# Where the value products of an attention loop stand in TensorE's order of work: four heads at a time, or both halves together

### What does this kernel compute?

```python
# B = 8 batches, d_model = 128, n = 256 positions, H = 16 heads of HD = 8
q = rope(proj(Wq, bq, layernorm(x))); k = rope(proj(Wk, bk, ctx)); v = proj(Wv, bv, ctx)
scores = jnp.einsum('bdhn,bdhm->bhnm', q, k) / np.float32(np.sqrt(HD))
prob = jax.nn.softmax(scores, axis=-1)
x = jnp.einsum('bhnm,bdhm->bdhn', prob, v)
out = jnp.einsum('oi,bin->bon', Wm, x.reshape(b, d_model, n)) + bm[None, :, None]
```

### Which lines change?

Nothing is computed otherwise. Of two turns, the first no longer has a half of the value products, and the second has both halves, one after the other, between its two `smax`.

```diff
                     scores(G)
                     if q:
                         smax(q.pop(0))
-                    if G >= 2:
-                        values(G // 2 - 1, g % 2)
+                    if G >= 2 and g % 2 == 1:
+                        values(G // 2 - 1, 0)
+                        values(G // 2 - 1, 1)
                     for _ in range(2 if G < RISE else 1):
                         if q:
                             smax(q.pop(0))
```

### What did one profiled run look like?

How to read it: one execution, slowest core, us unless ns; L and a number is a source line. 1 busy time by engine, 2 the same in 40 slices (tenths; PEclk the granted TensorE clock), 3 DMA queues, 4 the chain that set the end, 5 groups by cost and what they waited for, 6 DMA issues and landing times. The chain is left out here.

```text
span 467.5 us, 7501 instructions
## 1 busy us (share of the span) xinstructions
PE 410.8 (88%) x2821; PEld 267.4 (57%) x2821; DVE 285.2 (61%) x630; ACT 156.5 (33%) x282; POOL 110.4 (24%) x213
## 2 busy tenths in 40 slices
PE   0389995597978998899999788999999998899995
PEld 0377884564634565488886544555555544565553
DVE  1767999669636664515348788898888624241312
ACT  1322130111013475400110137667777783212110
POOL 0676889500312220002210010112221132100000
PEclk9778998569599998999999879999999999899999
DMA  6694225620146799260470234323430000000101
GB/s 195 198 286 129 67 58 153 185 89 0 31 117 199 227 241 228 69 182 0 110 168 0 63 77 94 91 65 103 105 96 12 4 1 1 0 2 0 46 0 45
DMA packets 38675, 43.67 MB, mean 93 GB/s; under 512 B 4928, under 2 KB 35044, under 8 KB 38628
## 3 DMA queue, kind: packets, MB, share of 16 engines
q1 hardware_dynamic: 36072, 40.77, 32.1%
q0 software_dynamic: 800, 2.10, 1.6%
q10 hardware_dynamic: 1768, 0.33, 0.4%
HBM read 36.65 MB, written 6.34 MB: 92 GB/s over the span
## 5 line engine op out<-in xcount | busy, mean ns | idle before, releaser
L1475 DVE TENSOR_REDUCE MX<-PS 128x2 f32<-128x512 f32 x128 | 84.5, 686 | 13.3 <-PE PS L1001 13.0
L697 ACT ACTIVATE R<-PS 128x1024 f32<-128x1024 f32 x64 | 65.4, 1023 | 39.6 <-PE PS L1059 39.3
L1032 PE MATMUL PS<-R 128*128 128x256 bf16 x384 | 47.5, 277 | 0.0
L440 POOL TENSOR_TENSOR RSB<-RSA,MH 128x2 f32<-128x2 f32 (+2 forms) x20 | 14.2, 712 | 121.4 <-DVE RSA L1253 73.6
L1074 PE MATMUL PS<-R 128*32 128x256 f32 x512 | 41.1, 394 | 1.4 <-ACT R L707 1.0
L1001 PE MATMUL PS<-R 72*128 72x256 bf16 x192 | 38.6, 285 | 3.9 <-DVE MX L1475 3.9
L1032 PEld LDWEIGHTS PS<-R 128*128 128x128 bf16 x384 | 38.0, 99 | 6.0
L1215 PE MATMUL PS<-WG,R 128*128 128x256 f32 x128 | 32.9, 403 | 1.3 <-DVE R L1642 1.2
L1642 DVE TENSOR_TENSOR R<-PS,R 128x512 f32<-128x512 f32 x16 | 11.0, 690 | 35.7 <-ACT R L764 35.7
L521 POOL DMA_INDIRECT R<-rows_d,IX x16 | 15.3, 957 | 66.1 <-PE PS L938 32.6
L1178 PE MATMUL PS<-CTX,WG 128*128 128x512 f32 x64 | 30.7, 602 | 0.0
(11 more groups left out here) (236 smaller groups left out, 738.7 us busy)
## 6 DMA issues: line engine op xcount, KB each, us to landing
WG<-in_L_ffn_w_gate_up_dram SPq DMA_DIRECT2D x12, 704.0 KB
R<-kparts_d SPq DMA_DIRECT2D x48, 96.0 KB
WD<-in_L_ffn_w_down_dram SPq DMA_DIRECT2D x12, 352.0 KB
R<-qparts_d SPq DMA_DIRECT2D x36, 96.0 KB
R<-in_L_ffn_w_gate_up_dram SPq DMA_DIRECT2D x4, 704.0 KB, 6.0
R<-kpad_d SPq DMA_DIRECT2D x1, 2048.0 KB, 8.1
kparts_d<-SA SPq DMA_DIRECT2D x8, 192.0 KB, 2.2
qparts_d<-WD SPq DMA_DIRECT2D x4, 384.0 KB, 3.8
```

The source lines that it names most:

```text
L697: act.activation(PX[:, G % 4].rearrange("p h m n -> p (h m n)"), PS[:, 2 * (G % 2):2 * (G % 2) + 2, :].rearrange("p a n -> p (a n)"), ACT. ...
L1032: last = pe.matmul(o, OHT[:, k, b * P:b * P + P], Y[:, k, s, :], start=False, stop=(k == KT0 - 1 and s == 2))
L1475: dve.tensor_reduce(MX[:, H % NH, :], PS[:, 4 + H % 2, :].rearrange("p (m n) -> p m n", m=LB), AX, ALU.max).then_inc(s_max, 1)
```

### How fast was the old version?

| | before |
|---|---|
| time, median of 3 runs | 468.57 us (466.83 to 474.13) |
| profiled execution, its own time | 470.64 us |
| its span in the trace | 467.5 us |
| PE busy / DVE busy / ACT busy / POOL busy | 410.8 / 285.2 / 156.5 / 110.4 us |
| granted TensorE clock, mean | 0.931 |
| value products, L1074: busy | 41.1 us, in 512 records |
| `smax`, L1001: busy | 38.6 us in the group that reads R alone |
| share of the chain that ended last: L1215, L1074, L1001, L1178, L1059 | 7%, 7%, 7%, 6%, 5% |

### What did the forecast say?

TensorE was taken to bound the loop, with VectorE close behind. Savings of 4.3 to 7 us against waits of 5 to 8 us came to near nothing, slightly slow: 470.0 us, range 464.0 to 476.0 us.

### What happened to the run time?

Run time went up by 0.53%.

The kernel after the change takes 468.67 us (median; 467.15 to 474.12), the kernel before, run beside it, 466.83 us (463.8 to 474.13), 42 runs of each. The ratio is 1.0053, with a 95% interval of 1.0037 to 1.0069: the change costs about 2.5 us.

A forecast was written before the change was run, and what follows sets the result against it.

The forecast's parts named there:

- TensorE's own order bounds the loop: Attention loop, 317 to 331 us: TensorE busy 13.96 of 14 us, so its gains or losses reach the end nearly whole.
- Two halves in a row save 0.14 us, perhaps a tenth more, for each of 31 pairs: Merged value products: second call starts 1.00 us after the first; 1.14 us apart; 4.3 us saved in all, up to 7.
- Smax c waits 0.2 us or longer, 0.2 to 0.3 us in each of the 26 pairs of turns that have smax: Smax c could begin 0.88 us after a, whose row maximum takes 1.08 us; cost 5 to 8 us in all.
- Between two smax nothing stands, so c is the one that waits: First turn of each pair: scores, smax a, smax b, scores, smax c; c stands still for about 0.2 us.
- The sum, slightly on the slow side: Whole kernel: -4.3 to -7 us of saving against +5 to +8 us of waits, near nothing, about 470 us.
- In the last turns, which have no smax, only the saving stays: Last six pairs of the loop: no smax and enough ScalarE slack, so merging saves there without new waits.
- The strongest other case, that VectorE catches up in every second turn: Loop's turn pairs: VectorE makes up its delay every second turn, nearly the whole saving stays, about 463 us.

### Why was the prediction right in its time, and which step failed?

The forecast was 470.0 us (464.0 to 476.0), 1.4 us slower than the 468.57 us known then. Measured were 468.67 us for the changed kernel against 466.83 us, 0.5% or about 2.5 us slower. The direction was right, and the time lay well inside the range.

A batch of the attention loop is eight turns, 0 to 7. A turn begins with TensorE's scores of two heads and has two score products for the row maxima (smax): a and b in an even turn, c and d in the odd turn after it. Each smax needs the bank whose row maximum VectorE takes from the smax two before it, so c waits for VectorE to have done a, and the next b for d. The change left the even turns without value products and gave the odd turns both halves.

The main cause of the outcome: the half of the value products that left the even turns (0.57 us of TensorE) was what covered VectorE's extra work there. Two places pay for it in every batch: TensorE starts the transposition of the row maxima in turn 4 0.87 us late, behind 2.0 us of row maximum, normalisation and splitting on VectorE, and it starts smax c of turn 1 0.66 us late, behind a layernorm's statistics. These were 0.21 and 0.08 us before the change. The ways through VectorE are as long as they were (2.42 us from smax d of turn 3 to the transposition in both orders, 1.63 and 1.62 us from smax a of turn 0 to c of turn 1); what shrank is TensorE's work beside them. With the old order back in those four turns of eight, and the new one kept in the others, a batch fell from 15.39 to 14.52 us (it was 14.63 before the change) and the kernel was 0.5% faster than before (ratio 0.9947, 0.9916 to 0.9977).

- *TensorE's own order bounds the loop.* Right for the order of before, where it was busy for 13.96 us of 14. After, it was busy for 13.16 and in the next stretch 12.65 us of 14, at full clock as well, and the rest is the new waits. The loop from its first to its last exponential grew from 118.4 to 121.7 us, of which four batches at full clock account for 3.0 us (0.76 us each).
- *Two halves in a row save 0.14 us, perhaps a tenth more, for each of 31 pairs.* Right. The least disturbed pair of turns, 6 and 7, became 0.16 us shorter although it has a new wait of 0.08 us, which makes 0.24 us, and all four pairs of a batch give 0.94 us when their new waits are taken off. With row maxima of half the length four pairs save 0.96 us. The Trainium skill, TensorEngine Tiling (Array Packing), Key Properties, says that changing the tiling mode, not just the tile, drains TensorE. The traces agree in that a change of shape costs time: the instruction after one call of four heads starts 0.57 us after the call's first, and after two calls in a row 1.00 us, not 1.14, and an smax is followed by value products after 0.31 us but by other full-width work after 0.23 us.
- *Smax c waits 0.2 us or longer, 0.2 to 0.3 us in each of the 26 pairs of turns that have smax.* This is the step that failed, in place and in size. It took one short distance, 0.88 us from smax a to c, and one price for all pairs. It did say that c waits longer where VectorE has a layernorm or a normalisation, but gave that nothing in the sum. The new waits are 1.70 us a batch, where four times 0.2 to 0.3 us makes 0.8 to 1.2. In turns 2 and 3 and in 6 and 7, transposes or the projection stand between smax b and the next scores, and c waits for nothing. In turn 5 it is 0.07 us late, as it was before the change. Only in turn 1 does c have a new wait, from 0.08 to 0.66 us; with the layernorm's statistics out of the way it was 0.22 us, the size that was forecast. The largest new wait, from 0.21 to 0.87 us, falls on an instruction that the sum had no term for, the transposition in turn 4.
- *Between two smax nothing stands, so c is the one that waits.* Half the picture: b waits too, for the row maximum of the smax d before it. In turns 6, 0 and 2 b starts 1.19 us after d, which is 0.08, 0.08 and 0.30 us late. The forecast had 1.08 us for that way.
- *The sum, slightly on the slow side.* Near in part by luck: the waits were above their forecast, the saving of 0.24 us a pair was at the top of its own, and the two errors took away from each other.
- *In the last turns, which have no smax, only the saving stays.* Borne out in sum: from the start of the exponential at 364.78 us before and 364.90 us after to the last one, at 385.64 and 384.99, the new order took 0.8 us less, even though its last transposition of maxima waits 1.15 us in that stretch (0.59 us before).
- *The strongest other case, that VectorE catches up in every second turn.* It nearly does in turns 6 and 7 (-0.16 us), in part in 2 and 3 (+0.05 us), and not in the two pairs with the layernorm statistics and the splitting of the maxima (+0.43 and +0.44 us). Moving the transposition one turn later left a batch at 15.45 us, since smax c of that turn then waited 1.04 us for a row maximum queued behind the same steps. Moving the statistics behind the row maxima cut one wait from 0.66 to 0.22 us and made one of 0.48 us two turns on. In all these orders the batch is set by how much of TensorE's work stands beside VectorE's fixed steps.

The 0.87 us in turn 4 is the length of VectorE's steps and no backlog that they meet: the 2.42 us from smax d of turn 3 to the transposition are the same in the old order, in the new one and with the old order put back in two or in four turns of eight, and row maxima of 0.42 us shorten them only to 2.26 us. What stays open is where the best order lies. Both halves together in the even turns was not tried.

### What carries over to other kernels?

When work is moved from one turn of a loop to another to save switches, look turn by turn at what it covered on the other engines. An average (VectorE busy for 12.47 us of 14) does not tell that the fixed extras of VectorE all fell in the turns that lost their cover. A quick test is to measure, before and after, the time from the instruction that hands work over to the one that waits for the answer: where it stays the same, the wait is made by missing cover. Merge only where the other engine has nothing extra: half the merges gave 0.5% here, and all of them lost 0.5%. And a wait that shows at one instruction behind an engine that works in order need not go away when that instruction is moved; here it went to the next one in line.

### What did the runs show of the hardware that was not expected?

The old order was not free of waits for VectorE, though the list of waits had nearly none for TensorE there: row maxima of 0.42 us and not 0.69 took 0.32 us off each batch, 14.63 to 14.31 us. A row maximum of twice the columns did not take twice the time: 421 to 423 ns for 256 columns and 684 to 686 ns for 512.

The start of the loop moved by 3.9 us between two profiled executions with the same instructions ahead of it, more than the change itself is worth. The granted clock in the first 50 us was 0.86 in the one and 0.97 in the other, but that was not the cause: the kernel with the old order back in turns 4 and 5 had 0.86 there too and started its loop at 264.3 us, and at 97 us of the span the two executions were still level (the first matmul of L893 at 97.1 and 97.0 us). They parted later. The first matmul of L929 started at 160.4 and 159.7 us, that of L1027 at 198.2 and 194.1 us. In the slower one TensorE stood 1.86 us for a transfer of weights at 183 us and then ran at a mean granted clock of 0.71 from 185 to 190 us, where the other had 1.00.
